# End of a state-space self attention: the last gate's silu after the last decay, two gates ahead of the last sums, and x and half of the output projection added by TensorE ahead

## The diff under test

The silu of z of the last group moves from between the last two decays to behind the last one on ScalarE. VectorE multiplies the first two tiles by silu(z) ahead of the last `gate_sums`, since their own sums are complete from the first half of the group. On TensorE a new function `last_y` replaces the last `add_up` and the two `y_project` calls: it first puts x of the last group into the two output banks by four matmuls with the identity, then does the last `add_up`, then adds the first two tiles' part of the projection, and then that of the last two tiles once these are gated. The two `residual` calls of GpSimd for the last group fall away, and the statistics wait for ScalarE's copies themselves.

```diff
-        def gate_by_z(engine, wait, g, m):
+        def gate_by_z(engine, wait, g, m, sums=DT_):
             wait(z_ready, g + 1)
-            wait(y_taken, DT_ * (g + 1))
+            wait(y_taken, DT_ * g + sums)
             engine.tensor_tensor(u[g % 3][:, m, :], u[g % 3][:, m, :], zs[:, m, :], ALU.mult).then_inc(yz_ready, 1)
...
+                def last_y():
+
+                    g = GROUPS - 1
+                    outs = [side("y", g, i) for i in range(2)]
+
+                    def half_of(b):
+                        return outs[b // 2][:, (b % 2) * D:(b % 2 + 1) * D]
+
+                    for b in range(NB):
+                        pe.matmul(half_of(b), net.ident[:], x_of(g)[:, b, :], start=b % 2 == 0, stop=False,
+                                  skip_group_check=True)
+                    add_up(total - 1)
+                    for first in (0, 2):
+                        pe.wait_ge(yz_ready, DT_ * g + first + 2)
+                        for b in range(NB):
+                            for m in (first, first + 1):
+                                mm = pe.matmul(half_of(b), u[g % 3][:, m, seq(b)], w_out[:, m, :], start=False,
+                                               stop=m == DT_ - 1, skip_group_check=True)
+                            if first and b % 2:
+                                mm.then_inc(filled, 1)
...
-                add_up(total - 1)
-                for i in range(2):
-                    y_project(GROUPS - 1, i)
+                last_y()
                 for f in range(FT):
                     turn(GROUPS - 1, f)
...
-                    if n == total - 2:
-                        silu_z(GROUPS - 1)
+                silu_z(GROUPS - 1)
                 for n in range(total - 2, total):
                     take_side(n)
...
                     for b in range(NB):
-                        dve.wait_ge(r_ready, 2 * g + b // 2 + 1)
+                        if g == GROUPS - 1:
+                            dve.wait_ge(taken, number["y", g, b // 2] + 1)
+                        else:
+                            dve.wait_ge(r_ready, 2 * g + b // 2 + 1)
...
+                for m in range(2):
+                    gate_by_z(nc.vector, dve.wait_ge, GROUPS - 1, m, 2)
                 gate_sums(GROUPS - 1, 1)
-                for m in range(DT_):
+                for m in range(2, DT_):
                     gate_by_z(nc.vector, dve.wait_ge, GROUPS - 1, m)
...
-                for i in range(2):
-                    residual(GROUPS - 1, i)
```

## The program it belongs to

```python
def _mamba(x, in_proj_w, conv_w, conv_b, x_proj_w, dt_proj_w, dt_proj_b, A_log, D, out_proj_w):
    xz = jnp.einsum('bld,ed->ble', x, in_proj_w)
    x_in, z = jnp.split(xz, 2, axis=-1)
    ...
    def step(h, inp):
        dt, bt, ct, xt = inp
        dA = jnp.exp(dt[:, :, None] * A[None])
        h = dA * h + dt[:, :, None] * bt[:, None, :] * xt[:, :, None]
        y = jnp.einsum('bds,bs->bd', h, ct) + D * xt
        return (h, y)
    ...
    return jnp.einsum('ble,de->bld', y * _silu(z), out_proj_w)
...
x = _layernorm(x + _L3_attn_ref(x, ...), axis=-1)
x = _layernorm(x + _L3_xattn_ref(x, ctx_1024, ctx_1024), axis=-1)
x = _layernorm(x + _L3_ffn_ref(x, ...), axis=-1)
```

## The kernel as it stood

| | |
|---|---|
| time, median of 3 runs | 2586.76 us (2579.5 to 2589.91) |
| profiled execution, its own time | 2564.78 us |
| span of the profiled execution | 2562.7 us |
| mean granted TensorE clock | 0.913 |
| PE busy (TensorE matmul) | 2064.0 us, 81% of the span |
| DVE busy (VectorE) | 1461.8 us, 57% |
| ACT busy (ScalarE) | 937.0 us, 37% |
| POOL busy (GpSimd) | 765.8 us, 30% |

### Its profile

How to read it: one execution, slowest core, us unless ns; L and a number is a source line. 1 busy time by engine, 2 the same in 40 slices (tenths; PEclk the granted TensorE clock), 3 DMA queues, 4 the chain that set the end, 5 groups by cost and what they waited for, 6 DMA issues and landing times. The chain is left out here.

```text
span 2562.7 us, 36952 instructions
## 1 busy us (share of the span) xinstructions
PE 2064.0 (81%) x13951; PEld 1454.8 (57%) x13951; DVE 1461.8 (57%) x2966; ACT 937.0 (37%) x1539; POOL 765.8 (30%) x549
## 2 busy tenths in 40 slices
PE   7987748884895784699667876997999999777998
PEld 5765535552795673699345643683344444326787
DVE  3785874457233567111754634235799899993533
ACT  3333413321111352232434420113675756442443
POOL 1121321224002201100340104004688898972000
PEclk9999978996898886799889988998999999998999
DMA  4217010001895100797100012392210101001000
GB/s 158 75 42 251 14 52 16 1 18 55 324 382 202 48 19 17 300 365 270 56 25 2 2 60 74 90 267 78 74 46 21 49 18 54 13 1 54 1 17 17
DMA packets 104576, 232.64 MB, mean 91 GB/s; under 512 B 10000, under 2 KB 77456, under 8 KB 95568
## 3 DMA queue, kind: packets, MB, share of 16 engines
q1 hardware_dynamic: 95664, 208.24, 23.4%
q0 software_dynamic: 7680, 20.98, 2.5%
q10 hardware_dynamic: 1056, 1.05, 0.1%
HBM read 174.27 MB, written 55.97 MB: 90 GB/s over the span
## 5 line engine op out<-in xcount | busy, mean ns | idle before, releaser
L3638 POOL TENSOR_TENSOR l_attn_ring<-l_attn_ring,l_attn_c_rows 128x1024 f32<-128x1024 f32 x128 | 301.5, 2356 | 83.9 <-DVE l_attn_ring L3527 83.9
L3527 DVE TENSOR_TENSOR_SCAN l_attn_ring<-bank,l_attn_ring 128x512 f32<-128x512 f32 x256 | 299.1, 1210 | 23.2 <-ACT bank L3410 18.7
L3254 PE MATMUL bank<-l_attn_ring,identity 128*128 128x512 f32 x512 | 250.3, 612 | 36.2 <-POOL l_attn_ring L3638 29.3
L3410 ACT ACTIVATE bank<-l_attn_step,l_attn_minus_exp_a_log 128x508 f32<-128x508 f32 x256 | 173.6, 685 | 165.0 <-DVE l_attn_ring L3527 164.6
L164 PE MATMUL bank<-x_features,weights 128*128 128x512 f32 x416 | 206.0, 634 | 28.3 <-issue 15.1
L3254 PEld LDWEIGHTS bank<-l_attn_ring,identity 128*128 128x128 f32 x512 | 95.5, 194 | 150.4 <-issue 103.9
L470 DVE TENSOR_REDUCE negmax_slots<-bank 128x16 f32<-128x2048 f32 x48 | 109.8, 2287 | 97.5 <-PE bank L361 97.1
L3521 DVE TENSOR_TENSOR l_attn_ring<-l_attn_step_times_input,bank 128x1024 f32<-128x1024 f32 x128 | 153.2, 1197 | 1.9 <-issue 1.3
L164 PEld LDWEIGHTS bank<-x_features,weights 128*128 128x128 f32 x416 | 81.3, 202 | 124.5 <-issue 106.8
L3984 DVE TENSOR_TENSOR l_ffn_hidden_low<-weights,l_ffn_hidden_high 128x512 fp32r<-128x512 f32 x64 | 44.2, 692 | 98.5 <-ACT l_ffn_hidden_high L3967 98.5
L173 PE MATMUL bank<-weights,x_features 128*128 128x256 f32 (+1 forms) x320 | 96.0, 457 | 5.3 <-ACT x_features L2579 2.1
(11 more groups left out here) (676 smaller groups left out, 4477.1 us busy)
## 6 DMA issues: line engine op xcount, KB each, us to landing
l_attn_tile_weights<-l_ffn_experts SPq DMA_DIRECT2D x22, 2180.0 KB, 9.6
ffn_experts_tile_weights<-l_ffn_experts_experts SPq DMA_DIRECT2D x37, 1024.0 KB, 7.8
expert_slots<-zeros SPq DMA_DIRECT2D x8, 2048.0 KB, 11.5
l_attn_c_rows<-state_outputs SPq DMA_DIRECT2D x64, 256.0 KB, 3.2
l_ffn_tile_weights<-l_ffn_experts SPq DMA_DIRECT2D x23, 512.0 KB, 4.6
expert_slots<-residual_sum SPq DMA_DIRECT2D x62, 128.0 KB, 8.5
expert_slots<-zeros SPq DMA_DIRECT2D x1, 5888.0 KB, 28.7
l_ffn_tile_x<-expert_slots SPq DMA_DIRECT2D x23, 256.0 KB, 4.2
```

Of the source, the lines that this page charges most:

```text
L3254: mm = pe.matmul(net.banks[SUMS[j]][:], net.ident[:], ring[n % 4][:, j, :], start=s == 0, stop=s == STATES - 1)
L3410: nc.scalar.activation(by_seq(net.banks[DECAY[j]][:])[:, :, 1:], by_seq(dt[:, m, :])[:, :, 1:], ACT.Exp, scale=a[:, m * STATES + s:m * STA ...
L3527: nc.vector.tensor_tensor_scan(ring[n % 4][:, j, :], net.banks[DECAY[j]][:], ring[n % 4][:, j, :], 0.0, ALU.mult, ALU.add).then_inc(state_ ...
L3638: tt(ring[n % 4][:], ring[n % 4][:], c_row[:, n % STATES, :].unsqueeze(1).broadcast_to([P, 2, T]), ALU.mult).then_inc(out_ready, 1)
```

## On the chip

Run time stayed within half a per cent, down by 0.38%.

The changed kernel takes 2573.8 us (median of 13 runs, 2570.52 to 2583.32) against 2584.58 us (median of 13 runs, 2577.53 to 2589.91). The ratio is 0.9962, with a 95% interval of 0.9951 to 0.9973: 0.38% less, or 9.8 us (7.0 to 12.7); the two medians by themselves differ by 10.8.

What follows compares the result with a forecast made beforehand. Some 30 us were taken as one chain, last scan to statistics, for whose x the cross attention waits. Terms -2.0, -7.1, -1.3 and +0.5 us sum to -9.9 us (0.38%): 2577 us, within 2565 to 2588.

Steps and rivals of the forecast that it cites:

- the likeliest case: Whole kernel: time within 0.5% of the kernel before, chance 0.63, against 0.33 for faster and 0.04 for slower.
- The projection starts as the last sums end and runs at full clock: TensorE, last sums to the projection's last bank: 7 us instead of 14.1, so -7.1 us.
- The rate in the forecast: Output projection: about 0.22 us per record of 256 columns, as in the sums, so 32 records take 6.9 us.
- If TensorE stays busy and so at full clock: Condition on the projection's 6.9 us; a low clock in its first half loses about 3.1 us, leaving -6.8 in all.
- The silu behind the last decay: ScalarE, last group: the last scan's 2.03 us wait for a decay behind silu and table reload goes, -2.0 us.
- x added by TensorE: Residual after the projection: 1.26 us and a hand-over leave the chain, -1.3 us.
- Identity matmuls held by the last side copy: Before the last sums: four matmuls wait for ScalarE's copy behind the silu, ending half a microsecond late, +0.5 us.
- the two that stayed behind the sums: VectorE's two remaining gates, 1.25 us, said to hide behind the projection's first half with the remaining sums, 1.5 us.

## Looking back

### Why the prediction was right, and where its steps were off

The forecast was 2577 us, 9.9 us or 0.38% less, within 0.5% as the likeliest case; measured were 2573.8 us and 0.38% (0.27 to 0.49). It counted from 2586.76 us, the median of three runs; that of thirteen is 2584.58, which is most of the difference between 2577 and 2573.8.

The main cause is the output projection. Its first half used to wait until VectorE had gated all four feature tiles. Done alone on the kernel before, two early gates and a projection in two parts shortened the stretch from the next-to-last drive product to the cross attention from 36.53 to 29.81 us; with only this taken out of the changed kernel the stretch grew from 25.79 to 31.62 us, and the time came back to 0.9992 (0.9978 to 1.0006) of the kernel before. So by the traces 5.8 to 6.7 of the 10.7 us saved in the stretch are the split's.

- **The projection starts as the last sums end and runs at full clock: -7.1 us forecast, -7.17 measured.** It holds two things. The overlap is worth 4.26 us: the first matmul comes 0.20 us ahead of VectorE's first instruction behind the sums instead of 4.06 behind it. The clock is worth 2.91 us: 9.98 to 7.07 us. With four unread matmuls put into the old gap the old projection ran at full clock and took 7.17 us with no overlap at all, so the second part is one of clock and not of order. The rate in the forecast, 0.22 us for 256 columns, is not what the row that it names gives: the last sums took 1.99 us for four records of 512 columns, 0.25 us for 256, by which 32 records would take 8.0 us and the term would be -6.1. The projection did run at 0.22 (7.07 us for 32).
- **"If TensorE stays busy and so at full clock" holds for the projection, but the cause is wider than the gap behind the sums.** With those four matmuls the clock fell earlier, in the last sums (0.61), behind a wait of 3.48 us for GpSimd's product, and the sums took 3.11 us; it was full again when the projection began, so that filling the gap kept it up is not shown. With the whole projection restored it stayed full (1.00) through the gap of 4.10 us and fell behind it (0.69 in the first half). Where TensorE's next real work follows the sums at once, five kernels of five show 7.07 us; where the gap is idle, two of two show 9.98 and 8.86.
- **The silu behind the last decay: -2.0 us forecast, -1.99 measured** when only its place differs (13.90 and 11.91 us from the next-to-last drive product to the sums' end), but not by the terms of the forecast, so this agreement is partly luck. The wait of 2.03 us for the decay goes, 0.35 us of contention on GpSimd's last product go with it, and the identity matmuls cost about as much.
- **x added by TensorE: -1.3 us forecast, -1.34 measured** from the projection to the turn, when only this is undone.
- **Identity matmuls held by the last side copy: +0.5 us forecast, +0.3 to 0.4 measured.** Without them the sums ended 0.29 us sooner, and with the copy ahead of the silu 0.34 us sooner.
- **The step that was missed: the clock behind the projection, and what two early gates cost.** The forecast left the stretch behind the statistics as it was. In the trace of the change the turn of the new x to features, from its first matmul to the first of the cross attention, took 2.96 instead of 3.55 us, at a clock of 0.61 instead of 0.50, and the first products of the cross attention then took 0.33 us more (9.22 instead of 8.89; 8.56 to 9.68 in the eight kernels traced). Together that is 12.18 instead of 12.44 us. The turn took 3.55 us in the kernel that differed only by the order of copy and silu, with the same 4.06 us of idle time before it; so this 0.6 us is not shown to belong to the change. The forecast also gave the two early gates no cost. It put the two that stayed behind the sums at 1.25 us, and these took 1.29; the early pair took 3.02 beside GpSimd's last product, off the path here, and where the silu stayed early it took 3.41 and delayed the sums.

Two things stay open. The split alone was timed at 0.9986 (0.9976 to 0.9996), 1.0 to 6.2 us, where its trace shows 6.6 up to the first output matmul of the cross attention; nothing behind that differs (222.69 and 222.75 us to the end), and ahead of the stretch profiled executions differ by up to 24 us with the same work. By time the split's share is therefore less sharply known: 3.6 us where it was added alone, and 0.30% or some 8 us between the changed kernel (0.9962) and the one without the split (0.9992), which were timed in separate sets of runs. And of the clock in this stretch only the one profiled execution of each kernel is known; how often it falls there in the others is not shown.

### What to carry to other kernels

At the end of a stage, where nothing is left to overlap, look at which operands of the last product are complete early and let the accumulation begin with those: it fills the gap in which another engine finishes the rest, and what the clock loses behind the gap comes on top (here 4.26 us of overlap, and 2.91 us of clock; 1.79 in the trace of the changed kernel with its projection whole, 8.86 instead of 7.07). A single function that needs another table belongs behind the last instruction of the old table that someone waits for; its detour here was a wait of 2.03 us. Before a load is moved onto a free engine, look at what runs beside it: a sum moved from GpSimd into TensorE's accumulation took 1.34 us off the chain at a cost of 0.29 ahead of the sums' end, while gates moved beside GpSimd's last product took over twice their time (3.02 instead of 1.29 us).

### What the runs showed of the hardware

VectorE's gate and GpSimd's product held each other up, and who came first decided who waited. The view of the tile of silu(z), once for the changed kernel and once for the kernel with the projection split alone (durations in ns: least, median, most):

```profile
L3171 DVE TENSOR_TENSOR l_attn_conv_silu<-l_attn_conv_silu,l_attn_silu_z x4: 679/688/2422, 2318.5 to 2324.9; 128x512 f32<-128x512 f32 x4
```

```profile
L3171 DVE TENSOR_TENSOR l_attn_conv_silu<-l_attn_conv_silu,l_attn_silu_z x4: 666/688/2828, 2321.3 to 2328.5; 128x512 f32<-128x512 f32 x4
```

In the changed kernel GpSimd's product began first (2318.05) and kept its 2.35 us; one gate, beginning at 2318.52, took 2.42 instead of 0.69 us. With the split alone the first gate began 0.16 us ahead of the product: the product then took 2.70 us, and one gate 2.83. The Trainium skill ("SBUF — State Buffer", section "Who interferes with whom") says that a VectorE instruction with two SBUF inputs contends with a GpSimd instruction that reads SBUF, and that whoever issues first makes the other block. The traces agree: 2.42 us behind the product, 2.70 instead of 2.35 us behind the gate.

A silu between two exponentials costs a table load on each side of it, 1.28 us each. In the kernel before the one ahead of the silu is

```profile
2295.93 1.28 ACT L3397 ACT_TABLE_LOAD   x1
```

and the one behind it begins at 2299.16. The Trainium skill ("ScalarE: Activation LUTs", section "What ACT_TABLE_LOAD costs") gives about 1283 ns for the load, and the rows agree.
